# A PNA pass over edge chunks: sums and squares by restarting scans instead of one-hot products

## The chip, the cores and the metric

The kernel runs on one core of a Trainium2 chip. The metric is the device time of one launch in microseconds, the median of several runs.

## The reference

Four graph layers follow each other, each on its own graph aggregation over the same 100,000 edges (6,250 nodes, 128 features, edges sorted by destination): GAT, GCN, PNA and GATv2. The change concerns the third, PNA, and a little of the second. Cut to that:

```python
m = concat([h[dst], h[src]], -1) @ W_pre + b_pre     # one row for each edge
cnt = segment_sum(ones, dst); mean = segment_sum(m, dst) / max(cnt, 1)
sq = segment_sum(m * m, dst) / max(cnt, 1)
std = sqrt(max(sq - mean * mean, 0) + STD_EPS)
lo, hi = segment_min(m, dst), segment_max(m, dst)    # 0 where a node has no edge
agg = concat([mean, lo, hi, std], -1)
out = concat([h, agg, agg * s1, agg * s2], -1) @ W_post + b_post
```

The part `h[src] @ W_pre` is the same for all edges of a source, so the kernel stores it as a table of one row per node (`tab2`) and gathers rows of it; the part of `h[dst]` is added once per node behind the aggregation (`OWN`).

## The kernel before

The edges lie in 782 chunks of 128, the nodes in 49 tiles of 128. A chunk whose edges go into more than one tile is worked once for each of them; chunk and tile together are a step, and there are up to 830, padded to 832, in 104 groups of eight (`GROUPS`). The engines are five instruction streams that wait for each other's semaphores; the order in each is written out by hand.

`moments_pass` is the aggregation of PNA. For each group k:

- GpSimd (lines 2077 to 2094) gathers 8 x 128 rows of `tab2` by index into `G`, a ring of four groups.
- TensorE turns them into `GT` (line 2247), so that edges lie along the free axis, 1,024 of them.
- VectorE runs two scans over `GT` (line 2231), one for the running minimum and one for the running maximum. A mask row from DRAM (`row_start`, loaded by SyncE into `MS` and negated by ScalarE into `MN`, line 2135) lets them start again at the first edge of each node: `XT[c] = op(mask[c] + XT[c-1], GT[c])`.
- TensorE turns `XT` back (line 2256), ScalarE copies it to `XB` (line 2147), and SyncE stores all 1,024 rows of 256 values in `ends2` (line 2116). At the last edge of each node this row holds the node's minimum and maximum.
- For sums and squares, ScalarE builds one-hot matrices `S` of node against edge (lines 2149 to 2158) and squares `G` (line 2140); TensorE multiplies them (lines 2272, 2273) and VectorE adds each step's product to its tile of the accumulator `ACC` (line 2189).

Behind the last gather, GpSimd fetches for the first six tiles the row of each node's last edge (`ends_of_tile`, line 1987, by the indices in `end_idx`, which VectorE works out at the pass's start). `pna_to_gatv2` is the next part: mean and deviation out of `ACC`, minimum and maximum out of the fetched rows, the product with `W_post`, and the tables for GATv2. Each part is a block: the next one's streams start when all five streams of this one have ended.

`sum_pass` is the aggregation of the second layer (GCN), over chunks for the gathers (`chunk_src`) and over steps for the rest. The chunks are padded to 784, of which GpSimd gathers 762. The other 22 are gathered row by row on the queues of SyncE (`SP_CHUNKS`: chunk 71 and every 64th after it) and ScalarE (`rows_by_register`, lines 1846 to 1861), 128 transfers of one row each. GpSimd reports group j as landed when it is three chunks into group j + 1 (line 1877), and waits there for the rows of those queues as well:

```python
pool.wait_ge(rows_in[q][n % 2], rows_until(n))
```

Of the kernel before, what the change touches and what calls it, by code (L numbers as in the profile page):

```python
# [17 lines left out]
P = 128  # L18
D = 128
# [34 lines left out]
PNA_AHEAD = 2  # L54


def whole_program_tensors(nc, ctx):
# [38 lines left out]
    for name, shape, dt in (  # L96
# [12 lines left out]
        ("ends2", ((STEPS + 1) * P, 2 * D), F32),  # L109
# [1687 lines left out]
def sum_pass(nc, g, table, ACC, w):  # L1797
# [5 lines left out]
    with ExitStack() as ctx:  # L1803
# [24 lines left out]
        start = sem("start")  # L1828
        nodes_in = sem("nodes_in")
# [33 lines left out]
        with nc.Block() as block:  # L1863
# [38 lines left out]
            @block.sync  # L1902
            def _(sp):
                clear_retired(g, sp)
                rows_by_register(sp, mybir.EngineType.SP, 0)

            @block.vector
            def _(dve):
# [10 lines left out]

                V.memset(G[:, :, D:AC], 1.0).then_inc(start, 1)  # L1920
# [48 lines left out]
class PnaFinish:  # L1969


    def __init__(self, nc, g, ctx, XR):
        self.nc, self.g = nc, g
        flat = XR[:].rearrange("p t d -> p (t d)")
        ends, own = PNA_RING * PNA_CP * 2 * D, PNA_RING * PNA_CP * D
        self.LH = flat[:, 0:ends].rearrange("p (r u m d) -> p r u m d", r=PNA_RING, u=PNA_CP, m=2)
        self.OWN = flat[:, ends:ends + own].rearrange("p (r u d) -> p r u d", r=PNA_RING, u=PNA_CP)
        self.rd, self.has, self.s1, self.s2 = (flat[:, ends + own + i * TILES:ends + own + (i + 1) * TILES] for i in range(4))
# [7 lines left out]
    def ends_of_tile(self, pool, j, u, t, rows=(STEPS + 1) * P):  # L1986
        pool.indirect_dma_start(out=self.LH[:, j % PNA_RING, u].rearrange("p m d -> p (m d)"), out_offset=None, in_=self.g["ends2"][0:rows, :],
                                in_offset=bass.IndirectOffsetOnAxis(ap=self.g["end_idx"][:, t:t + 1], axis=0)).then_inc(self.lh_in[j % PNA_RING], 16)
# [19 lines left out]
def moments_pass(nc, g, table, extremes, ACC, fin):  # L2008
# [6 lines left out]
    Q = 4  # L2015
    PAIRS = GROUP // 2
    with ExitStack() as ctx:
# [6 lines left out]
        SQ = sb("SQ", [P, 2, GROUP, D])  # L2024
        S = sb("S", [P, 2, GROUP, P])
        MS = sb("MS", [P, 4, SLOTS], BF16)
        MN = sb("MN", [P, 2, SLOTS], BF16)
        XT = sb("XT", [P, 2, 2, SLOTS])
        XB = sb("XB", [P, 2, PAIRS, 2, 2 * D])
        zero = sb("zero", [P, 2 * D])  # L2030
        LOC = sb("LOC", [P, 2, GROUP])
        APART = sb("APART", [P, GROUP, P], BF16)
        GT = ctx.enter_context(nc.psum_tensor(name + "GT", [P, SLOTS], F32))
        BK = ctx.enter_context(nc.psum_tensor(name + "BK", [P, 2, 512], F32))
        OUT = ctx.enter_context(nc.psum_tensor(name + "OUT", [P, 3, 512], F32))
# [8 lines left out]
        tile_base = sb("tile_base", [P, TILES], I32)  # L2044
# [4 lines left out]
        early = fin.ahead(PNA_AHEAD)  # L2049
        for t in range(len(early)):  # L2050
            assert (t + CHUNKS) // GROUP <= GROUPS - 4 - 1
        indexed = sem("indexed")
        based = sem("based")
# [3 lines left out]
        masks_in = [sem(f"masks_in{b}") for b in range(4)]  # L2057
        stored = [[sem(f"stored{c}{q}") for q in range(PAIRS)] for c in range(2)]
        zero_stored = sem("zero_stored")
        stood = sem("p_stood")  # L2060
        start = sem("start")
        loc_in = sem("loc_in")
        apart_done = sem("apart_done")
        gt_done = sem("gt_done")
        mn_done = sem("mn_done")
        scanned = sem("scanned")
        s_done = sem("s_done")
        sq_done = sem("sq_done")
        bk_done = sem("bk_done")
        xb_done = sem("xb_done")  # L2070
        pair_done = sem("pair_done")
        acc_done = sem("acc_done")

        with nc.Block() as block:
            @block.gpsimd
            def _(pool):
                for k in range(GROUPS):
                    if k == 1:
                        pool.iota(tile_base[:], pattern=[[P, TILES]], base=P - 1, channel_multiplier=0).then_inc(based, 1)
                    for s in range(GROUP):  # L2080
                        if k >= Q:
                            if s < 3:
                                pool.wait_ge(pair_done, (k - Q) * PAIRS + s + 1)
                            elif s == 3:
                                pool.wait_ge(gt_done, k - 1)
                            elif s == 4:
                                pool.wait_ge(bk_done, PAIRS * (k - 3) + 2)
                            elif s == 5:
                                pool.wait_ge(pair_done, (k - Q + 1) * PAIRS)
                            elif s == 6:  # L2090
                                pool.wait_ge(xb_done, PAIRS * (k - 3) + 3)
                            else:
                                pool.wait_ge(xb_done, PAIRS * (k - 2))
                        gather_step(g, pool, table[:, :], G[:, k % Q, s, :], k * GROUP + s, gathered[k % Q])
                pool.wait_ge(zero_stored, 16)
                for c in range(2):
                    for q in range(PAIRS):
                        pool.wait_ge(stored[c][q], 16 * (GROUPS // 2 - 2))
                for j, u, t in early:
                    fin.ends_of_tile(pool, j, u, t, (GROUPS - 4) * SLOTS + P)  # L2100

            @block.sync
            def _(sp):
# [3 lines left out]
                def masks(k, b):  # L2107
                    sp.dma_start(MS[:, b, :], g["row_start"][bass.ds(k * SLOTS, SLOTS)].partition_broadcast(P)).then_inc(masks_in[b], 16)

                def body(k, i, b):  # L2110
                    if not (isinstance(k, int) and k >= GROUPS - 4):
                        sp.wait_ge(scanned, 2 * k + 2)
                        masks(k + 4, b)
                    for q in range(PAIRS):
                        sp.wait_ge(xb_done, PAIRS * k + q + 1)
                        sp.dma_start(rows[:, bass.ds(k * GROUP + 2 * q + 1, 2), :], XB[:, b % 2, q]).then_inc(stored[b % 2][q], 16)
                for b in range(4):
                    masks(b, b)
                sp.wait_ge(start, 3)
                sp.dma_start(rows[:, 0, :], zero[:]).then_inc(zero_stored, 16)  # L2120
                in_groups_of_four(sp, body)
# [3 lines left out]
                for c in range(2):  # L2125
                    for q in range(PAIRS):
                        sp.wait_ge(stored[c][q], 16 * (GROUPS // 2))

            @block.scalar
            def _(act):  # L2130
                def minus_masks(k, i, b):

                    wait_alone(act, masks_in[b], 16 * (i + 1), stood)
                    wait_alone(act, scanned, 2 * k - 3, stood)
                    nc.scalar.activation(MN[:, b % 2], MS[:, b, :], ACT.Copy, scale=-1.0).then_inc(mn_done, 1)

                def squares(k, i, b):
                    wait_alone(act, gathered[b], base[b] + 16 * GROUP * (i + 1), stood)
                    wait_alone(act, pair_done, PAIRS * (k - 1), stood)
                    nc.scalar.activation(SQ[:, b % 2], G[:, b], ACT.Square).then_inc(sq_done, 1)  # L2140

                def back(k, i, b):
# [765 lines left out]
```

## Time and profile before

| | |
|---|---|
| median of 3 runs | 4671.6 us (4668.2 to 4674.1) |
| the profiled execution | 4680.3 us |
| its span | 4678.1 us |
| PE, PEld, DVE, ACT, POOL busy | 71%, 61%, 67%, 52%, 70% |
| HBM read, written | 327 MB, 134 MB |
| mean granted clock of TensorE, share of full | 0.743 |

The span runs from the first to the last instruction. In 40 slices of 117 us, the GAT pass lies in slices 1 to 9, the GCN pass in 11 to 18, the PNA pass in 20 to 28 and the GATv2 pass behind slice 31. The granted clock is told as a share of 2.4 GHz; only 0.5 and 1 are levels, other values are means over a stretch. PE, DVE, ACT, POOL and SP are TensorE, VectorE, ScalarE, GpSimd and SyncE; PEld is the loading of weights, a q behind a name is the engine's instruction stream. An operation's idle time is that of its engine just in front of it, and behind `<-` stands what ended it; "issue" is time in which the engine waited for nothing that the profile shows.

### The profile page before, as it was taken

How to read it: one execution, taken by the hardware profiler on the slowest of the kernel's cores; microseconds unless marked ns; L12 is line 12 of the kernel's file. 1: busy time of each engine (PE TensorE's matmuls, PEld its weight loads, DVE VectorE, ACT ScalarE, POOL GpSimd, SP SyncE). 2: the span in 40 equal slices, each digit the busy share in tenths (PEclk: the TensorE clock that was granted, in tenths of full speed). 3: DMA queues.
4: the chain of work that ended last, by engine and by line, in shares of the span. 5: the costliest groups of instructions: out<-in, count | busy, mean ns of one | idle time of the engine just before them, and what ended most of it. 6: DMA issues, size and time to landing. Idle time of an engine off the chain costs nothing. (4 is left out here: it accounts for less than half of the span.)

```text
span 4678.1 us, 85930 instructions
## 1 busy us (share of the span) xinstructions
PE 3306.5 (71%) x21401; PEld 2868.6 (61%) x21401; DVE 3129.2 (67%) x8139; ACT 2444.3 (52%) x5474; POOL 3282.4 (70%) x3485
## 2 busy tenths in 40 slices
PE   4888888887533433344576777777796888888886
PEld 3666666666533333334566677667665777777776
DVE  5888888888533333334577777777656776666676
ACT  4766666664300000000777777777535666666665
POOL 4777777775677777776677777777524777777774
PEclk7555555555756566556899999999997888888887
DMA  7333333332122222221466666666513333333332
GB/s 139 88 88 89 87 87 88 86 88 53 50 55 56 55 56 55 56 54 41 151 188 183 182 185 187 182 186 188 148 57 79 82 82 80 82 81 80 82 81 73
DMA packets 373416, 469.23 MB, mean 100 GB/s; under 512 B 106649, under 2 KB 276655, under 8 KB 372940
## 3 DMA queue, kind: packets, MB, share of 16 engines
q0 software_dynamic: 106944, 224.90, 20.4%
q1 hardware_dynamic: 259046, 236.40, 16.9%
q8 instruction: 194, 3.18, 0.3%
q10 hardware_dynamic: 6950, 2.44, 0.2%
q14 instruction: 282, 2.31, 0.2%
HBM read 327.41 MB, written 134.06 MB: 99 GB/s over the span
## 5 line engine op out<-in xcount | busy, mean ns | idle before, releaser
L891 POOL DMA_INDIRECT e_G<-dr_tab,src_idx x832 | 796.6, 957 | 273.8 <-issue 236.6
L891 POOL DMA_INDIRECT v_G<-dr_tab,src_idx x832 | 794.2, 955 | 254.0 <-issue 246.4
L891 POOL DMA_INDIRECT m_G<-dr_tab,src_idx x832 | 787.1, 946 | 262.4 <-issue 210.3
L1879 POOL DMA_INDIRECT s_G<-dr_tab,chunk_src x762 | 721.0, 946 | 236.3 <-issue 225.6
L1962 PE MATMUL s_OUT<-s_G,s_S 128*128 x1664 | 374.2, 416 | 566.8 <-POOLq L1872 521.7
L1962 PEld LDWEIGHTS s_OUT<-s_G,s_S 128*128 128x128 f32 x1664 | 349.1, 320 | 591.6 <-issue 591.6
L1917 DVE TENSOR_TENSOR ACC<-ACC,s_OUT 128x129 f32 x832 | 241.2, 290 | 599.3 <-PE s_OUT L1962 489.7
L1319 PE MATMUL e_OUT<-e_RH,e_S 128*128 128x144 f32 x1664 | 511.4, 476 | 2.2 <-DVE e_RH L1205 2.2
L2189 DVE TENSOR_TENSOR ACC<-ACC,m_OUT 128x256 f32 x832 | 347.4, 418 | 236.0 <-PE m_OUT L2273 121.2
L2472 ACT COPY f_AT<-r_TP 128x512 f32<-128x512 f32 (+1 forms) x13 | 7.2, 555 | 949.8 <-PE r_TP L2494 949.8
L1319 PEld LDWEIGHTS e_OUT<-e_RH,e_S 128*128 128x128 f32 x1664 | 405.1, 327 | 35.4 <-issue 21.7
L2272 PE MATMUL m_OUT<-m_G,m_S 128*128 128x128 f32 x1664 | 339.2, 287 | 58.7 <-DVE ACC L2189 58.1
L2147 ACT COPY m_XB<-m_BK 128x512 f32<-128x512 f32 x416 | 226.8, 588 | 230.7 <-PE m_BK L2256 227.5
L1660 DVE SCALAR_TENSOR_TENSOR ACC<-ACC,v_R,v_OUT 128x129 f32 x832 | 287.3, 345 | 86.4 <-DVE ACC L1660 3.1
L2273 PE MATMUL m_OUT<-m_SQ,m_S 128*128 128x128 f32 x1664 | 329.4, 280 | 0.0
L1231 DVE TENSOR_TENSOR ACC<-ACC,e_OUT 128x144 f32 x832 | 252.7, 304 | 88.4 <-DVE ACC L1231 2.5
L2272 PEld LDWEIGHTS m_OUT<-m_G,m_S 128*128 128x128 f32 x1664 | 262.3, 199 | 80.0 <-issue 77.5
L2247 PE MATMUL m_GT<-eye,m_G 128*128 128x128 f32 x832 | 132.5, 311 | 243.5 <-DMA m_G<-dr_tab,src_idx 201.3
L1751 PE MATMUL v_OUT<-v_RH,v_S 128*128 128x129 f32 x1664 | 287.2, 325 | 0.8 <-DVE ACC L1660 0.8
L1704 PE MATMUL v_NX<-v_ST,v_XR 128*128 128x128 bf16 x2496 | 258.7, 266 | 13.8 <-DVE v_others L1587 13.5
L1534 ACT COPY v_NXS<-v_NX 128x512 f32<-128x512 f32 x208 | 121.0, 582 | 278.6 <-PE v_NX L1704 273.5
L1078 ACT ACTIVATE e_APART<-iota_row,e_LOC 128x128 bf16<-128x128 f32 x832 | 264.1, 388 | 3.4
(381 smaller groups left out, 8169.2 us busy)
## 6 DMA issues: line engine op xcount, KB each, us to landing
dr_ends<-m_XB SPq DMA_DIRECT2D x416, 256.0 KB, 3.4
e_LR<-dr_row_loc SPq DMA_DIRECT2D x104, 256.0 KB
m_MS<-dr_row_start SPq DMA_DIRECT2D x104, 256.0 KB, 3.3
v_LR<-dr_row_loc SPq DMA_DIRECT2D x104, 256.0 KB
s_G<-dr_tab SPq DMA_DIRECT2D x1408, 0.5 KB
s_G<-dr_tab ACTq DMA_DIRECT2D x1408, 0.5 KB
e_G<-dr_tab,src_idx POOLq DMA_INDIRECT x832
m_G<-dr_tab,src_idx POOLq DMA_INDIRECT x832
```

The lines of the kernel that those rows point to most:

```text
L891: pool.indirect_dma_start(out=out, out_offset=None, in_=table, in_offset=bass.IndirectOffsetOnAxis(ap=g["src_idx"][:, step:step + 1], axis ...
L1078: ins = nc.scalar.activation(APART[:, s, :], g["iota_row"][:], ACT.Square, bias=LOC[:, b, s:s + 1], scale=-1.0)
L1231: V.tensor_tensor(dst, dst, OUT[:, s // 3, (s % 3) * AC:(s % 3 + 1) * AC], ALU.add).then_inc(acc_done, 1)
L1319: nc.tensor.matmul(OUT[:, s // 3, (s % 3) * AC:(s % 3 + 1) * AC], S[:, b % 2, s, :], RH[:, b % 2, s, :], start=True, stop=True).then_inc(m ...
L1660: V.scalar_tensor_tensor(dst, dst, R[:, b % 2, s:s + 1], OUT[:, s // 3, (s % 3) * AC:(s % 3 + 1) * AC], ALU.mult, ALU.add).then_inc(acc_do ...
L1704: ins = nc.tensor.matmul(NX[:, s * P:(s + 1) * P], XR[:, bass.ds(tiles[step], 1), part, :].rearrange("p o d -> p (o d)"), ST[:, b % 2, ste ...
L1751: nc.tensor.matmul(OUT[:, s // 3, (s % 3) * AC:(s % 3 + 1) * AC], S[:, b % 2, s, :], RH[:, s, :], start=True, stop=True).then_inc(mm_done, 1)
L1879: pool.indirect_dma_start(out=G[:, c % (RING * GROUP), 0:D], out_offset=None, in_=table[:, :], in_offset=bass.IndirectOffsetOnAxis(ap=g["c ...
L1962: ins = nc.tensor.matmul(OUT[:, b, s // PER, (s % PER) * AC:(s % PER + 1) * AC], S[:, b, s, :], G[:, bass.ds(slot, 1), :].rearrange("p o c ...
L2189: V.tensor_tensor(dst, dst, OUT[:, q % 3, (s % 2) * 2 * D:(s % 2 + 1) * 2 * D], ALU.add).then_inc(acc_done, 1)
L2272: nc.tensor.matmul(OUT[:, q % 3, lo:lo + D], S[:, c, s, :], G[:, b, s, :], start=True, stop=True)
L2273: ins = nc.tensor.matmul(OUT[:, q % 3, lo + D:lo + 2 * D], S[:, c, s, :], SQ[:, c, s, :], start=True, stop=True)
```

## The change

The pass runs over 98 groups of eight chunks (`PICKS`, the last of six) instead of 104 groups of eight steps. The one-hots, the products, `ACC` and its additions go. Four scans take the place of two: sum (state times `SAME` plus the row), minimum, maximum, and sum of squares, of `SQT`, which ScalarE now squares out of `GT`. `SAME` is 1 where an edge has the same node as the one before it and 0 where it doesn't; ScalarE makes the two masks of the extremes out of it (`UP`, `DOWN`). A stored row has 512 values, and the next part fetches all four quantities with it (`ENDS`), so `mean` and `sq` are read from there.

The row `row_same` is made in `sum_pass`: SyncE loads `dst` and the last node of each chunk, VectorE compares neighbours at k == 2, and SyncE stores the result.

```diff
-        ("ends2", ((STEPS + 1) * P, 2 * D), F32),
+        ("row_same", (SPAD * P,), BF16),
+        ("ends2", ((PICKED + 1) * P, 4 * D), F32),
...
@@ sum_pass, SyncE
                 clear_retired(g, sp)
+                nodes = w["dst"]
...
+                sp.wait_ge(dst_clear, 2)
+                sp.dma_start(DST[:, 0:blocks, :], nodes[0:blocks * P * P].rearrange("(k p e) -> p k e", p=P, e=P)).then_inc(dst_in, 16)
...
+                sp.dma_start(BEFORE[1:P, 0:1], lasts[0:P - 1, :], allow_slow_non_contiguous=True).then_inc(dst_in, 16)
...
+                sp.wait_ge(same_done, 2)
+                sp.dma_start(g["row_same"].rearrange("(k p e) -> p k e", p=P, e=P), SAME[:]).then_inc(same_out, 16)
                 rows_by_register(sp, mybir.EngineType.SP, 0)
+                sp.wait_ge(same_out, 16)
@@ sum_pass, VectorE
+                V.memset(DST[:], -1).then_inc(dst_clear, 1)
+                V.memset(BEFORE[:], -1).then_inc(dst_clear, 1)
...
                     if not (isinstance(k, int) and k == 0):
                         add(k - 1, 1 - b)
+                    if k == 2:
+                        dve.wait_ge(dst_in, 16 * 6)
+                        V.tensor_copy(DSTF[:], DST[:]).then_inc(dst_float, 1)
+                        V.tensor_copy(BEFOREF[:], BEFORE[:]).then_inc(dst_float, 1)
+                        dve.wait_ge(dst_float, 2)
+                        V.tensor_tensor(SAME[:, :, 1:P], DSTF[:, :, 1:P], DSTF[:, :, 0:P - 1], ALU.is_equal).then_inc(same_done, 1)
+                        V.tensor_tensor(SAME[:, :, 0:1], DSTF[:, :, 0:1], BEFOREF[:].unsqueeze(2), ALU.is_equal).then_inc(same_done, 1)
@@ moments_pass, GpSimd
+                for k in range(PICKS):
+                    wait(pool, gt_done, k - Q + 1)
+                    for c in range(k * GROUP, min((k + 1) * GROUP, CHUNKS)):
+                        pool.indirect_dma_start(out=G[:, k % Q, c % GROUP, :], out_offset=None, in_=table[:, :],
...
-                        pool.wait_ge(stored[c][q], 16 * (GROUPS // 2 - 2))
-                for j, u, t in early:
-                    fin.ends_of_tile(pool, j, u, t, (GROUPS - 4) * SLOTS + P)
+                        pool.wait_ge(stored[c][q], 16 * (PICKS // 2))
+                for j, u, t in fin.ahead(PNA_AHEAD):
+                    fin.ends_of_tile(pool, j, u, t)
@@ moments_pass, ScalarE
+                def back(k, m):
+                    for h in range(2):
+                        n = halves(k, m) + h
+                        act.wait_ge(bk_done, n + 1)
+                        if m == 0 and k >= 2:
+                            for q in (2 * h, 2 * h + 1):
+                                act.wait_ge(stored[k % 2][q], 16 * (k // 2))
+                        nc.scalar.copy(XB[:, k % 2, 4 * h:4 * h + 4, m, :], BK[:, n % BANKS, :].rearrange("p (s d) -> p s d", s=4)).then_inc(xb_done, 1)
...
+                for k in range(PICKS):
+                    for m in range(PARTS):
+                        back(k, m)
+                    if k + 2 < PICKS:
+                        squares(k + 2)
+                        resets(k + 2)
@@ moments_pass, VectorE
+                    for m, (keep, rows, joined, op) in enumerate((
+                            (same, GT[:, c], ALU.mult, ALU.add), (UP[:, c], GT[:, c], ALU.add, ALU.min),
+                            (DOWN[:, c], GT[:, c], ALU.add, ALU.max), (same, SQT[:, c], ALU.mult, ALU.add))):
...
+                        V.tensor_tensor_scan(out=XT[:, c, m, :], data0=keep, data1=rows,
+                                             initial=XT[:, 1 - c, m, SLOTS - 1:SLOTS], op0=joined, op1=op).then_inc(scanned, 1)
@@ moments_pass, TensorE
+                for k in range(PICKS):
+                    for m in range(PARTS - 1):
+                        turn_back(k, m)
+                    if k + 2 < PICKS:
+                        turn(k + 2)
+                    turn_back(k, PARTS - 1)
@@ pna_to_gatv2, VectorE
+                    dve.wait_ge(lh_in[j % RING], 16 * sum(st.width(i) for i in range(j % RING, j + 1, RING)))
+                    V.tensor_tensor(mean(j), mean(j), by_tile(rd, j), ALU.mult).then_inc(meaned, 1)
```

The order on SyncE at the start of `sum_pass`, before. `s_INDEX` holds the source indices of its chunks; the last row is the first of its 1,408 row transfers:

```order
L1902 UNCONDITIONAL_BRANCH
L199 ISA x28
L1849 DMA s_INDEX<-in_src_dram 1x128 x11
L1857 TENSOR_LOAD s_INDEX
L1861 ISA
L1861 DMA s_G<-dr_tab 1x128
```

And now, with what each row waits for:

```order
L1921 DMA s_DST<-in_dst_dram 128x6x128 [waits s_dst_clear]
L1922 DMA s_DST<-in_dst_dram 13x128
L1924 DMA s_DST<-in_dst_dram 1x32
L1925 DMA s_BEFORE<-in_dst_dram 127x1
L1926 DMA s_BEFORE<-in_dst_dram 128x5x1
L1928 DMA s_BEFORE<-in_dst_dram 14x1
L1931 DMA dr_row_same<-s_SAME 128x7x128 [waits s_same_done]
L1861 DMA s_INDEX<-in_src_dram 1x128 x11
L1869 TENSOR_LOAD s_INDEX [waits s_sp_index_in]
L1873 ISA
L1873 DMA s_G<-dr_tab 1x128
```

Seven transfers and a wait for VectorE (`s_same_done`) stand in front of the index loads; the row transfers follow as before.

VectorE in a group of `moments_pass`, before (the order calls a scan SCALAR_TENSOR_TENSOR; the last two rows come eight times):

```order
L2231 SCALAR_TENSOR_TENSOR m_XT<-m_MN,m_XT,m_GT 128x1024
L156 TENSOR_LOAD rows
L2231 SCALAR_TENSOR_TENSOR m_XT<-m_MS,m_XT,m_GT 128x1024
L2189 ISA
L2189 TENSOR_TENSOR ACC<-ACC,m_OUT 128x256
```

And now, where `XR3n` is the memory in which `SQT` lies:

```order
L2235 SCALAR_TENSOR_TENSOR m_XT<-m_SAME,m_XT,m_GT 128x1024
L2235 SCALAR_TENSOR_TENSOR m_XT<-m_UP,m_XT,m_GT 128x1024
L2235 SCALAR_TENSOR_TENSOR m_XT<-m_DOWN,m_XT,m_GT 128x1024
L2235 SCALAR_TENSOR_TENSOR m_XT<-m_SAME,m_XT,XR3n 128x1024
L2235 SCALAR_TENSOR_TENSOR m_XT<-m_SAME,m_XT,m_GT 128x1024
```

Two scans and eight additions became four scans, and the next group's follow at once.

TensorE between two turns of `m_G`, before (the pair `m_OUT` comes 16 times a group):

```order
L2272 MATMUL m_OUT<-m_G,m_S 128x128
L2273 MATMUL m_OUT<-m_SQ,m_S 128x128
L2247 MATMUL m_GT<-eye,m_G 128x128 x8
L2256 MATMUL m_BK<-eye,m_XT 128x128 x8
L2272 MATMUL m_OUT<-m_G,m_S 128x128
L2273 MATMUL m_OUT<-m_SQ,m_S 128x128
L2272 MATMUL m_OUT<-m_G,m_S 128x128
```

And now, from the start of the pass:

```order
L2245 MATMUL m_GT<-eye,m_G 128x128 x16
L2264 MATMUL m_UPTO<-m_digits,m_not_later 128x147
L2264 MATMUL m_UPTO<-m_digits,m_all_ones 128x147
L2255 MATMUL m_BK<-eye,m_XT 128x128 x24
L2245 MATMUL m_GT<-eye,m_G 128x128 x8
L2255 MATMUL m_BK<-eye,m_XT 128x128 x32
```

Two groups are turned ahead, the products are gone, and a group has 8 transposes in and 32 back.

## Rows read from the trace of the kernel before

**Rows 1.** The page: busy time of each engine, and the granted clock in 40 slices.

```profile
PE 3306.5 (71%) x21401; PEld 2868.6 (61%) x21401; DVE 3129.2 (67%) x8139; ACT 2444.3 (52%) x5474; POOL 3282.4 (70%) x3485
...
PEclk7555555555756566556899999999997888888887
```

**Rows 2.** All gathers of the PNA pass (one line's instructions): duration min/median/max, first and last start.

```profile
L891 POOL DMA_INDIRECT m_G<-dr_tab,src_idx x832: 941/947/1063, 2285.1 to 3324.7; - x167
```

**Rows 3.** Timeline at the start of the next part: start us, duration us, engine.

```profile
3348.62 0.56 DVE L2731 TENSOR_TENSOR ACC<-ACC,XR3n 128x384 f32<-128x384 f32 x1 [0.54 <-PEq L2074]
```

**Rows 4.** Groups of the PNA pass, 2270 to 3380 us: busy us, mean ns, idle before.

```profile
L891 POOL DMA_INDIRECT m_G<-dr_tab,src_idx x832 | 787.1, 946 | 262.4 <-issue 210.3 <-PE m_BK L2256 15.9 <-PE m_OUT L2273 13.7
L2189 DVE TENSOR_TENSOR ACC<-ACC,m_OUT 128x256 f32 x832 | 347.4, 418 | 236.0 <-PE m_OUT L2273 121.2 <-DVE ACC L2189 55.7 <-issue 0.2
...
L2231 DVE TENSOR_TENSOR_SCAN m_XT<-m_MN,m_XT,m_GT 128x1024 f32<-128x1024 bf16 x104 | 243.4, 2340 | 7.1 <-PE m_GT L2247 6.1 <-ACT m_MN L2135 0.8 <-issue 0.3
...
L2147 ACT COPY m_XB<-m_BK 128x512 f32<-128x512 f32 x416 | 226.8, 588 | 230.7 <-PE m_BK L2256 227.5 <-issue 1.4
...
L2135 ACT ACTIVATE m_MN<-m_MS 128x1024 bf16<-128x1024 bf16 x104 | 111.1, 1069 | 0.0
L2140 ACT ACTIVATE m_SQ<-m_G 128x1024 f32<-128x1024 f32 x104 | 108.3, 1042 | 0.0
```

**Rows 5.** All gathers of the GCN pass, as rows 2.

```profile
L1879 POOL DMA_INDIRECT s_G<-dr_tab,chunk_src x762: 943/947/1063, 1238.4 to 2191.4; - x191
```

**Rows 6.** Timeline of one group of the PNA pass.

```profile
2701.15 1.07 ACT L2147 COPY m_XB<-m_BK 128x512 f32<-128x512 f32 x2
...
2703.91 2.34 DVE L2231 TENSOR_TENSOR_SCAN m_XT<-m_MN,m_XT,m_GT 128x1024 f32<-128x1024 bf16 x1
...
2704.42 0.94 POOL L891 DMA_INDIRECT m_G<-dr_tab,src_idx  x1 [0.30 <-issue]
...
2706.16 2.32 DVE L2231 TENSOR_TENSOR_SCAN m_XT<-m_MS,m_XT,m_GT 128x1024 f32<-128x1024 bf16 x1
```

**Rows 7.** Timeline of TensorE alone, 3110 to 3126 us.

```profile
3117.31 1.94 PE L2247 MATMUL m_GT<-eye,m_G 128*128 128x128 f32 x8 [2.94 <-DMA m_G<-dr_tab,src_idx]
3119.05 1.61 PE L2256 MATMUL m_BK<-eye,m_XT 128*128 128x128 f32 x8
...
3121.39 1.04 PE L2256 MATMUL m_BK<-eye,m_XT 128*128 128x128 f32 x8
```

**Rows 8.** DMA, 2400 to 3200 us: packets, MB, share; size, us to landing.

```profile
q1 hardware_dynamic: 98443, 104.68, 40.2%
q0 software_dynamic: 20450, 41.92, 20.7%
...
dr_ends<-m_XB SPq DMA_DIRECT2D x320, 256.0 KB, 3.4
```

**Rows 9.** Windows: us, busy us of PE, PEld, DVE, ACT, POOL, clock, DMA share, GB/s.

```profile
2275.00:2280.00 5.00, 3.80 (x35) 3.60 (x33) 1.58 (x3) 2.20 (x6) 0.97 (x2) 1.00 0.95 302
2400.00:3200.00 800.00, 579.20 (x4478) 549.21 (x4477) 619.08 (x797) 620.59 (x1280) 604.83 (x641) 0.93 0.61 184
```

**Rows 10.** Timeline at the first landing of the PNA pass.

```profile
2293.99 0.95 POOL L891 DMA_INDIRECT m_G<-dr_tab,src_idx  x1 [0.30 <-issue]
...
2296.61 1.97 PE L2247 MATMUL m_GT<-eye,m_G 128*128 128x128 f32 x8 [9.68 <-DMA m_G<-dr_tab,src_idx]
```

**Rows 11.** Timeline at the start of the GCN pass.

```profile
1239.63 3.22 SPq L1849 DMA_DIRECT2D s_INDEX<-in_src_dram  x11
...
1244.86 36.91 SPq L1861 DMA_DIRECT2D s_G<-dr_tab  x72
...
1266.86 3.31 DVE L1917 TENSOR_TENSOR ACC<-ACC,s_OUT 128x129 f32 x8
```

**Rows 12.** Windows around rows 7, columns as rows 9.

```profile
3117.00:3120.00 3.00, 2.69 (x13) 2.72 (x14) 1.58 (x4) 0.38 (x1) 2.27 (x3) 0.50 0.46 135
3120.00:3123.00 3.00, 2.60 (x22) 2.39 (x21) 1.16 (x3) 2.11 (x5) 2.39 (x3) 0.97 0.62 186
```

More of the change, by code:

```diff
@@ L54 @@
 PNA_AHEAD = 2
+ROWS_INDEXED = 10
 def whole_program_tensors(nc, ctx):
@@ L1974, in __init__ @@
         flat = XR[:].rearrange("p t d -> p (t d)")
[L1975 to L1978, printed above, removed]
+        own = PNA_RING * PNA_CP * D
+        self.ENDS = ctx.enter_context(nc.sbuf_tensor("ENDS", [P, PNA_RING, PNA_CP, 4, D], F32))
+        self.OWN = flat[:, 0:own].rearrange("p (r u d) -> p r u d", r=PNA_RING, u=PNA_CP)
+        self.rd, self.has, self.s1, self.s2 = (flat[:, own + i * TILES:own + (i + 1) * TILES] for i in range(4))
+        self.spare = flat[:, own + 4 * TILES:]
         self.lh_in = [ctx.enter_context(nc.semaphore(f"lh_in{b}")) for b in range(PNA_RING)]
@@ L2105, in _, with same @@
                 rows = extremes.rearrange("(s p) c -> p s c", p=P)
[L2107 to L2113, printed above, removed]
-                    for q in range(PAIRS):
[L2115 to L2121, printed above, removed]
+                def same(k):
+                    sp.dma_start(SAME[:, k % 4, :], g["row_same"][k * SLOTS:(k + 1) * SLOTS].partition_broadcast(P)).then_inc(same_in[k % 4], 16)
+                for k in range(4):
+                    same(k)
+                sp.wait_ge(start, 4)
+                sp.dma_start(rows[:, 0, :], zero).then_inc(zero_stored, 16)
+                for k in range(PICKS):
+                    if k + 4 < PICKS:
+                        sp.wait_ge(scanned, PARTS * (k + 1))
+                        same(k + 4)
+                    for q in range(PAIRS):
+                        sp.wait_ge(xb_done, halves(k, PARTS - 1) + q // 2 + 1)
+                        sp.dma_start(rows[:, k * GROUP + 2 * q + 1:k * GROUP + 2 * q + 3, :],
+                                     XB[:, k % 2, 2 * q:2 * q + 2].rearrange("p s m d -> p s (m d)")).then_inc(stored[k % 2][q], 16)
                 for j in range(PNA_RING):
@@ L2137, in squares @@
[L2137 to L2142, printed above, removed]
-                    for q in range(PAIRS):
-                        wait_alone(act, bk_done, PAIRS * k + q + 1, stood)
-                        if not (isinstance(k, int) and k < 2):
-                            wait_alone(act, stored[b % 2][q], 16 * (2 * i + b // 2), stood)
-                        nc.scalar.copy(XB[:, b % 2, q], BK[:, q % 2, :].rearrange("p (s c) -> p s c", s=2)).then_inc(xb_done, 1)
@@ L2221, in _ @@
                 fin.factors_of_counts(dve, chain, logs)
[L2223 to L2225 removed]
+                for k in range(PICKS):
+                    c = k % 2
+                    same = SAME[:, k % 4, :]
+                    dve.wait_ge(same_in[k % 4], 16 * (k // 4 + 1))
                     dve.wait_ge(gt_done, k + 1)
[L2227 to L2236 removed]
@@ L2288, in _ @@
+                pe.wait_ge(start, 4)
+                turn(0)
+                turn(1)
                 pe.wait_ge(indexed, 3)
@@ L2675, in turn @@
                     wait(pe, hp_in, t - 1)
-                    for a, part in enumerate((mean[:, t, :], LH[:, j % RING, u, 0, :], LH[:, j % RING, u, 1, :], sq[:, t, :])):
-                        ins = nc.tensor.transpose(st.TP[:, t % 2, a * P:(a + 1) * P], part, g["eye"][:])
+                    for a in range(4):
+                        ins = nc.tensor.transpose(st.TP[:, t % 2, a * P:(a + 1) * P], ENDS[:, j % RING, u, a, :], g["eye"][:])
                     ins.then_inc(p_turned, 1)
```

273 lines of the change are left out of this document (106 added, 167 removed).

## Prediction

> **What bounds the kernel now.** I read the page first, then the groups of instructions of the PNA pass, then its gathers alone, then the timeline of a few groups. The page says that TensorE is busiest over the whole span, 71% [rows 1]; that mean decides nothing here. The pass lasts from 2285.1 us (first gather) to 3348.6 us (first VectorE instruction of the part behind it) [rows 2, 3]. In it GpSimd issues 832 gathers, and its idle time is put down to "issue" for 210 of 262 us [rows 4]. First and last gather start 1039.6 us apart, over 831 steps: 1.251 us each, or 10.01 us for a group of eight [rows 2]. The timeline has the same step: 0.94 us of work, 0.30 us of issue [rows 6]. So the descriptors of the gathers set the pace from end to end. VectorE is busy for 243 + 241 + 347 us and ScalarE has waits of 230 us in front of its copies alone [rows 4]; both could go faster, and neither would help. The GCN pass has the same shape: 762 gathers over 953 us, 1.252 us each [rows 5].
>
> **The gathers.** The change gathers 782 chunks where 832 steps were gathered. 50 x 1.251 = 62.6 us leave the path, if nothing else in a group comes to need more than 10.01 us. So every engine has to be priced per group of the new pass.
>
> - VectorE: four scans of 128x1024, no additions. One lasts 2.32 to 2.34 us; two in a row start 2.25 us apart [rows 6]. Four take 9.0 us. The two new kinds multiply and add instead of adding and taking an extreme, and the fourth reads SBUF where the others read PSUM; no row has these. Taken as equal; were each 2.34 with no overlap, 9.4 us. Both are under 10.01. The 832 additions (0.418 us each) go, and with them a wait.
> - ScalarE: eight copies at 0.535 us (two in 1.07) [rows 6], a square at 1.04, two resets at 1.07, priced as the negated mask was [rows 4]: 4.3 + 1.0 + 2.1 = 7.5 us. The one-hots go. It was priced from SBUF reads; the copies from PSUM show that this costs a few tens of ns.
> - TensorE: 8 + 32 transposes instead of 56 instructions. At the full clock eight take 1.04 us with their tail, at the low one 1.94 [rows 7], 0.11 and 0.21 us apart: 4.5 or 8.6 us a group.
> - SyncE: five DMA issues a group, as before, each a fraction of a us.
> - Transfers: a row stored grows from 1 to 2 KB. Over 800 us of the pass the hardware queue moved 104.7 MB in 40.2% of 16 engines, 20.3 GB/s an engine, the gathers 41.9 MB in 20.7%, 15.8 GB/s [rows 8]. A new group moves 2.36 MB in stores and masks and 0.52 MB in gathers: (116 + 33)/16 = 9.3 us. This is the narrowest margin, 93% of the group's time, and 288 GB/s where 184 flowed; 302 GB/s was reached in one stretch at a share of 0.95 [rows 9]. If a 2 KB packet is cheaper per byte than two of 1 KB, it is 8 us; if the engines lose a tenth to each other, it is over 10.
>
> All stay under 10.01 us, so the gathers go on setting the pace and VectorE now waits for them. I take -62.6 us.
>
> **The end of the pass** is longer. Before, the rows of the first six tiles were fetched right behind the last gather, since they needed only early stores; the last gather began at 3324.7 and VectorE began the next part 23.9 us later [rows 2, 3]. Now a tile's sums come only from these rows, and GpSimd waits for the last store before it fetches. From the last gather's start: landing 2.6 us (started 2293.99, transposes at 2296.61) [rows 10], transposes 1.9, an earlier group's last quantity, whose two copies stand between them and the squares, 1.5, squares 1.0: 7.0. The scans of the group before end at about +9; four more, +18.0; transposes and two copies back 2.6, +20.6. Each store is now 512 KB; one of 256 KB took 3.4 us [rows 8], so the last two take some 2.5 us fixed and 3.5 us for 1 MB at 302 GB/s: +26.6. Six fetches at 1.25 and the end of the block: +34.6. Against 23.9 that is +10.7 us. Bounds: +4 if the group before ends early and the stores land in 3.4 us, +18 if the queues are full. Once the next part runs, TensorE's transposes and products lead there as before; 49 fetches at 1.25 us are 61 us beside some 150.
>
> **The GCN pass** gets work that looks free and isn't. SyncE issues six loads of `dst`, then waits until VectorE has compared neighbours, which happens behind the additions of its second group, and only then starts its own gathering by registers. VectorE ends those additions at 1266.86 + 3.31 = 1270.2 us [rows 11]; two operations of 128x896, priced as ScalarE's 128x1024 square of 1.04 us [rows 4], and two tiny ones end at about 1272.7. SyncE's index loads started at 1239.6 [rows 11] and now start at about 1273: 33 us late. Its first chunk (number 71) takes 128 row transfers at 0.513 us (72 in 36.9 [rows 11]), so it was issued at 1310.5 and will be at 1344, landed at 1346. GpSimd reports this chunk ahead of its 75th gather, due at 1238.4 + 74 x 1.252 = 1331. It is the pacing engine and waits in line: +14.5 us. The next of SyncE's chunks is due 62 gathers (78 us) later and takes it 66, so the lateness isn't felt twice. ScalarE's queue starts as before. The scattered 4-byte loads have 30 us to land behind this; the bound is 0 (SyncE is let go early) to +25 (they land later than the additions end).
>
> **Sum.** -62.6 + 10.7 + 14.5 = -37.4 us. From the profiled execution's 4680.3 us (span 4678.1, 2.2 outside) that is 4642.9; the median of the runs is 8.7 us below the profiled one, so 4671.6 - 37.4 = 4634 us.
>
> **Rivals.**
>
> *The clock stays low.* The new pass has nothing but transposes. At 1.2 GHz TensorE needs 8.6 us a group and is chained to ScalarE: while that squares and makes resets (3.2 us), three banks let it prepare three of eight halves; then 0.65 us, five halves at 0.86, a turn of 1.7, a tail of 0.9 follow: 10.7 us. 98 x 0.7 = 69 us, giving 4703, slower than before. It decides from 10.4 us a group. Against it: after a pause, TensorE did 16 transposes and nothing else from 3117.31 [rows 7], at a granted clock of 0.50, and from 3120 on it was 0.97 [rows 12]. At the low clock the new TensorE would be nearly always busy, so it rises again; it will also fall in each group's pause. I expect a mean between 0.6 and 0.9, absorbed by 2 us of slack. The Trainium skill (TensorE: Matmul & The Clock Gate, Part 4: PE-mode transpose) says that the full clock "doesn't engage" for transposes, since they don't count as busy in the same way; by that rule the time would be the 4703 just worked out. The trace speaks against the rule. Chance 0.07.
>
> *The transfers bind.* The same 9.3 us with a tenth or more lost: 10.6 us a group, +58 us, 4692, slower. From 10.4 on the gain is gone. For it: the stores come in bursts of 2 MB and read-side packets wait among them. Against: ring buffers of four groups, and shares of about 1 were held for microseconds. The Trainium skill (DMA: Bandwidth & Descriptors, Specifications) gives about 358 GB/s per core for HBM; by that a group's 2.88 MB would need an estimated 8.1 us and this rival would be out. No row here reaches that rate. Chance 0.17.
>
> *SyncE's lateness doesn't cost.* Then 4671.6 - 51.9 = 4620. Chance 0.10.
>
> *Scans slower than taken:* beyond 2.5 us each VectorE leads; 2.55 gives 10.2 a group, +19 us, 4653. Chance 0.06. The forecast itself: 0.60.
>
> **Numbers.** 0.2% (9 us) is about what a measurement of this kernel can tell from no change. Forecast 4634, its own range 4622 to 4652. The range for 8 in 10 reaches from 4614 (no GCN wait, the short end) to 4690 (most of the transfers' case). Faster: 0.60 + 0.10 + 0.06 and a part of the transfers' case, 0.78; same 0.06; slower 0.16.
>
> **What would show it.** Gathers of the PNA pass 1.25 us apart and 977 us from first to last; VectorE waiting for m_GT; a DMA share near 0.9; a pause of some 14 us in GpSimd's gathers near 1331 us with the share put down to rows or to the queue; the next part's first VectorE work some 35 us behind the last gather. Gathers further apart than 1.27 us in the pass, or VectorE without a pause, would make the prediction wrong.

## The result and the profile after

The changed kernel takes **4791.8 us** (median of 4 runs, 4787.1 to 4793.9); beside it on the same chip the kernel before took 4672.9 us. The ratio is 1.0254, with a 95% interval of 1.0236 to 1.0272: slower by 119 us, where 38 us less had been forecast.

The profiled executions differ by 113.7 us of span (4791.8 against 4678.1). Cut at the same events, in us:

| stretch | before | after | difference | forecast |
|---|---|---|---|---|
| up to the first gather of the GCN pass | 1238.4 | 1239.1 | +0.7 | 0 |
| from there to the first gather of the PNA pass | 1046.7 | 1060.3 | +13.6 | +14.5 |
| first to last gather of the PNA pass | 1039.6 | 1121.1 | +81.5 | -62.6 |
| last gather to VectorE's first work on the next part | 23.9 | 43.4 | +19.5 | +10.7 |
| the rest | 1329.5 | 1327.9 | -1.6 | 0 |

All gathers of both passes, as [rows 2, 5]: duration min/median/max in ns, first and last start in us.

```profile
L2113 POOL DMA_INDIRECT m_G<-dr_tab,chunk_src x782: 940/944/3005, 2299.4 to 3420.5; - x196
...
L1891 POOL DMA_INDIRECT s_G<-dr_tab,chunk_src x762: 938/944/1142, 1239.1 to 2207.3; - x191
```

The median gather of the PNA pass is as short as before, but the longest took 3.0 us, and the steps are 1121.1 / 781 = 1.435 us apart instead of 1.251. The groups of instructions of the pass (2299 to 3421 us: busy us, mean ns, idle before), as [rows 4], show that GpSimd waited for nobody:

```profile
L2113 POOL DMA_INDIRECT m_G<-dr_tab,chunk_src x782 | 884.0, 1130 | 247.2 <-issue 238.1 <-POOLq L2415 9.1
...
L2171 ACT COPY m_XB<-m_BK 128x512 f32<-128x512 f32 x760 | 409.3, 602 | 412.3 <-PE m_BK L2255 409.4 <-issue 0.6
L2235 DVE TENSOR_TENSOR_SCAN m_XT<-m_SAME,m_XT,m_GT 128x1024 f32<-128x1024 bf16 x97 | 227.1, 2341 | 224.7 <-PE m_BK L2255 224.4 <-issue 0.2
L2235 DVE TENSOR_TENSOR_SCAN m_XT<-m_SAME,m_XT,XR3n 128x1024 f32<-128x1024 bf16 x96 | 223.2, 2325 | 0.0
...
L2245 PE MATMUL m_GT<-eye,m_G 128*128 128x128 f32 x776 | 151.6, 360 | 234.1 <-DMA m_G<-dr_tab,chunk_src 223.6 <-DVE m_XT L2235 10.1
```

The gathers alone are busy for 884.0 us where 832 of them took 787.1 [rows 4]. Over the pass VectorE stands still for 225 us in front of the first scans of the groups, TensorE for 224 us in front of m_GT, waiting for a gather to land. Counted through the timeline of the pass, 96 gathers last 1.8 us or more, one in nearly each of the 98 groups, and all together last 145 us longer than at 0.95 us each. Together with the forecast that is -62.6 + 145 = +82.4 us, beside the +81.5 measured. The timeline says when they occur (start us, duration us, engine; the first lines are the start of the GCN pass, the others one group of the PNA pass):

```profile
1273.41 0.39 SPq L1931 DMA_DIRECT2D dr_row_same<-s_SAME  x1
1273.84 3.51 SPq L1861 DMA_DIRECT2D s_INDEX<-in_src_dram  x11
...
1330.57 0.94 POOL L1891 DMA_INDIRECT s_G<-dr_tab,chunk_src  x1 [0.30 <-DMA s_G<-dr_tab]
1348.98 0.94 POOL L1891 DMA_INDIRECT s_G<-dr_tab,chunk_src  x1 [17.46 <-issue]
...
2700.14 2.32 DVE L2235 TENSOR_TENSOR_SCAN m_XT<-m_DOWN,m_XT,m_GT 128x1024 f32<-128x1024 bf16 x1
2700.50 0.94 POOL L2113 DMA_INDIRECT m_G<-dr_tab,chunk_src  x1 [0.30 <-issue]
2701.74 0.94 POOL L2113 DMA_INDIRECT m_G<-dr_tab,chunk_src  x1 [0.30 <-issue]
2702.38 2.32 DVE L2235 TENSOR_TENSOR_SCAN m_XT<-m_SAME,m_XT,XR3n 128x1024 f32<-128x1024 bf16 x1
2702.99 2.46 POOL L2113 DMA_INDIRECT m_G<-dr_tab,chunk_src  x1 [0.30 <-issue]
...
2707.32 3.13 SPq L2142 DMA_DIRECT2D dr_ends<-m_XB  x4
...
2715.92 2.33 DVE L2235 TENSOR_TENSOR_SCAN m_XT<-m_SAME,m_XT,XR3n 128x1024 f32<-128x1024 bf16 x1
...
2716.99 2.00 POOL L2113 DMA_INDIRECT m_G<-dr_tab,chunk_src  x1 [0.30 <-issue]
```

The fourth scan (its rows are in XR3n, SBUF) ends at 2704.70; the gather that GpSimd began at 2702.99 ends at 2705.45, 0.75 us later. In the next lines the scan ends at 2718.25 and the gather at 2718.99, again 0.74 us later, though that gather started 1.1 us into the scan and not 0.6. So what is fixed is the distance from the scan's end, not the gather's length. Over the pass, 97 gathers start inside a fourth scan and 96 of them are long; the other starts 0.04 us into it. 505 start inside one of the three scans whose rows are in PSUM (m_GT) while no fourth scan is under way, and the longest of them takes 0.955 us. Nor is any long of the 93 that start inside a one-hot comparison of the GCN pass before (at most 0.962 us): its s_NODES is a PSUM tensor.

The timeline of the kernel before already had this, behind the part that the prediction looked at: VectorE's subtractions of two SBUF tensors at the start of the GATv2 pass, and the gathers beside them (two of six, and one behind them).

```profile
3582.51 1.09 DVE L1583 TENSOR_TENSOR v_XR<-XR3n,v_XR 128x896 bf16<-128x896 f32 x1
3584.52 1.08 DVE L1583 TENSOR_TENSOR v_XR<-XR3n,v_XR 128x896 bf16<-128x896 f32 x1
...
3582.62 1.79 POOL L891 DMA_INDIRECT v_G<-dr_tab,src_idx  x1 [0.30 <-issue]
3584.72 1.70 POOL L891 DMA_INDIRECT v_G<-dr_tab,src_idx  x1 [0.30 <-issue]
...
3594.74 0.95 POOL L891 DMA_INDIRECT v_G<-dr_tab,src_idx  x1 [0.30 <-issue]
```

Each of the six gathers begun beside such a subtraction ends 0.82 us behind it (3584.72 + 1.70 against 3584.52 + 1.08); with the subtractions over, a gather takes 0.95 us again. Two inputs in SBUF are not needed for it. In the changed kernel's GCN pass VectorE's conversion of `dst` (s_DSTF<-s_DST, 128x896, one input, in SBUF) runs from 1271.42 to 1272.04 us, and the one gather begun inside it, at 1271.71, takes 1.14 us and ends 0.82 us behind it. Every gather of the four passes that takes 1.1 us or more, in both kernels' traces, began inside an instruction of VectorE that reads no rows from PSUM (for one of them, inside a scan of which the initial value alone lies there).

### The profile page after: what moved, and what is told of

Same layout as the page of the kernel before. It is cut to its first block and busy times, and to the rows that moved or that the text cites. A ratio compares the mean times of both kernels' runs of the same rounds, so it can differ in the third digit from the quotient of the medians.

```text
span 4791.8 us, 79159 instructions
## 1 busy us (share of the span) xinstructions
PE 3212.9 (67%) x19497; PEld 2744.2 (57%) x19497; DVE 3210.8 (67%) x7496; ACT 2330.2 (49%) x4887; POOL 3374.4 (70%) x3434
## 5 line engine op out<-in xcount | busy, mean ns | idle before, releaser
L2113 POOL DMA_INDIRECT m_G<-dr_tab,chunk_src x782 | 884.0, 1130 | 247.2 <-issue 238.1
L2255 PE MATMUL m_BK<-eye,m_XT 128*128 128x128 f32 x3136 | 529.6, 335 | 248.0 <-ACT m_XB L2171 237.7
L2255 PEld LDWEIGHTS m_BK<-eye,m_XT 128*128 128x128 f32 x3136 | 469.8, 177 | 290.7 <-ACT m_XB L2171 260.7
L2171 ACT COPY m_XB<-m_BK 128x512 f32<-128x512 f32 x784 | 421.9, 603 | 418.2 <-PE m_BK L2255 415.3
L2235 DVE TENSOR_TENSOR_SCAN m_XT<-m_SAME,m_XT,m_GT 128x1024 f32<-128x1024 bf16 x98 | 229.4, 2341 | 227.8 <-PE m_BK L2255 227.4
L2245 PE MATMUL m_GT<-eye,m_G 128*128 128x128 f32 x784 | 153.0, 360 | 237.3 <-DMA m_G<-dr_tab,chunk_src 226.9
L2245 PEld LDWEIGHTS m_GT<-eye,m_G 128*128 128x128 f32 x784 | 124.4, 188 | 266.0 <-issue 187.4
L1551 ACT ACTIVATE v_RH<-v_G,v_PW 128x129 f32<-128x129 f32 x832 | 255.2, 389 | 3.8 <-ACT v_PW L1547 0.4
```

Of the source, the lines that this page charges most:

```text
L1551: nc.scalar.activation(RH[:, s, :], G[:, b, s, 0:AC], ACT.Copy, scale=PW[:, s:s + 1]).then_inc(rh_done, 1)
L2113: pool.indirect_dma_start(out=G[:, k % Q, c % GROUP, :], out_offset=None, in_=table[:, :], in_offset=bass.IndirectOffsetOnAxis(ap=g["chunk ...
L2171: nc.scalar.copy(XB[:, k % 2, 4 * h:4 * h + 4, m, :], BK[:, n % BANKS, :].rearrange("p (s d) -> p s d", s=4)).then_inc(xb_done, 1)
L2245: ins = nc.tensor.transpose(GT[:, k % 2, s * P:(s + 1) * P], G[:, k % Q, s, :], g["eye"][:])
L2255: ins = nc.tensor.transpose(BK[:, n % BANKS, s * P:(s + 1) * P], XT[:, k % 2, m, (4 * h + s) * P:(4 * h + s + 1) * P], g["eye"][:])
```

## The experiments

The **port theory**: a gather that GpSimd begins while VectorE runs an instruction with two inputs in SBUF is held until that instruction ends. The Trainium skill (SBUF — State Buffer, Who interferes with whom) has this as a rule: such an instruction of VectorE "contends with a GpSimd instruction that reads SBUF", through a port that the two share, and the later one waits. The trace agrees, with 96 of 97. The same section reports that `tensor_tensor` did not stall a DMA in a probe, and gives as an inferred reason that making descriptors needs the port's write side. Here the measurement says otherwise: six of six gathers are held beside subtractions, which are of that kind. The port theory's rivals are the **transfer theory** (the 2 MB bursts of stores fill the queues and hold up the gathers' descriptors; the long gathers lie near them in the timeline) and the **chain theory** (TensorE and ScalarE, at a granted clock of 0.77 in the pass, set the group). The first four kernels and the eleventh were measured once each; beside the first four the kernel before took 4680.1 us. Their differences are tens of us, where the four runs of the changed kernel lie within 7.

**1. The rows of the fourth scan from PSUM.**

```
- (DOWN[:, c], GT[:, c], ALU.add, ALU.max), (same, SQT[:, c], ALU.mult, ALU.add))):
+ (DOWN[:, c], GT[:, c], ALU.add, ALU.max), (same, GT[:, c], ALU.mult, ALU.add))):
```

TensorE's next turn waits for that scan too.

> The changed kernel, but the fourth scan of a group reads its rows from PSUM (m_GT) where it read the squares from SBUF. ScalarE still makes the squares; they are not summed, so the sum of squares is left out. Everything else, stores and transfers too, stays. Port theory (a gather that GpSimd begins while VectorE runs a scan with both inputs in SBUF is held until that scan ends): no gather over 1.0 us, 10.0 us a group, first to last gather 977 us where it was 1121, the end of the pass some 5 us shorter, 4640 in all (-145 to -155). Transfer theory (2 MB of stores a group fill the queues and hold up the gathers' descriptors): unchanged, 4792 within 10. Chain theory (TensorE and ScalarE at the low clock set the group): unchanged, 4792.

Measured: 4642.6 us. All gathers of the pass:

```profile
L2113 POOL DMA_INDIRECT m_G<-dr_tab,chunk_src x782: 940/944/1070, 2294.8 to 3269.9; - x196
```

No gather is long, and first and last are 975.1 us apart, 146.0 less than in the changed kernel. The window from 2450 to 3250 us (columns as [rows 9]) shows the transfers at full load meanwhile:

```profile
2450.00:3250.00 800.00, 504.00 (x3198) 450.21 (x3197) 722.43 (x322) 569.64 (x880) 604.64 (x642) 0.81 0.87 289
```

289 GB/s at a share of 0.87, and the gathers keep their pace. The changed kernel moved only 251 GB/s in the same window: its transfers were slowed by the gathers, not the reverse. The chain theory is out too: TensorE and ScalarE have the same work as in the changed kernel, at a granted clock of 0.80 over the pass, and the time falls by 149 us.

**2. Half the bytes stored.**

```
- rows[:, k * GROUP + 2 * q + 1:k * GROUP + 2 * q + 3, :], XB[:, k % 2, 2 * q:2 * q + 2]
+ rows[:, k * GROUP + 2 * q + 1:k * GROUP + 2 * q + 3, :], XB[:, k % 2, 2 * q:2 * q + 2, 0:2]
```

The rows in DRAM and the fetches are 1 KB too.

> The changed kernel, but of a row stored only the first two of the four quantities (1 KB of 2 KB) are stored and fetched back; the maximum and the sum of squares are scanned and copied as before and then left out. Port theory: one stretched gather in each group as before, 1.43 to 1.44 us from gather to gather; only the end of the pass is shorter by 2 to 5 us: 4785 to 4792. Transfer theory: the share of the DMA engines falls from 0.74 to some 0.5, most of the stretching goes, 4640 to 4700. Chain theory: unchanged.

Measured: 4785.5 us. The gathers and the window:

```profile
L2113 POOL DMA_INDIRECT m_G<-dr_tab,chunk_src x782: 941/947/3001, 2297.9 to 3417.9; - x196
```

```profile
2450.00:3250.00 800.00, 465.23 (x2772) 415.19 (x2772) 630.49 (x279) 499.28 (x766) 630.46 (x557) 0.80 0.56 160
```

At 160 GB/s the pass takes the same 1120.0 us with the same long gathers. The transfer theory is out for the pass. The bytes do count at its end: from the last gather to the next part it is 34.9 us, where the changed kernel has 43.4.

**3. A second scan from SBUF.**

```
- (UP[:, c], GT[:, c], ALU.add, ALU.min)
+ (UP[:, c], SQT[:, c], ALU.add, ALU.min)
```

> The changed kernel, but the second scan (the minimum) reads the squares in SBUF too; minima of the squares stand where minima of the values are due. Same instructions, same transfers. Port theory: two stretched gathers in each group, another 1.3 to 1.5 us each: first to last gather 1250 to 1270 us, 4920 to 4940. Transfer and chain theories: unchanged, 4792 within 10.

Measured: 4971.8 us, more than expected by 32 us.

```profile
L2113 POOL DMA_INDIRECT m_G<-dr_tab,chunk_src x782: 940/944/3013, 2296.5 to 3601.1; - x196
```

192 gathers are held (96 at each of the two scans), again with their ends 0.75 us behind the scan's, and first and last are 1304.6 us apart: +183.5. The direction and the place are the port theory's; the size is not 1.5 but 1.9 us a group. The hold depends on how far into the scan a gather starts, and with two such scans a group the gathers released by the one meet the next early (they last 1.45 us too long on average at the second scan, 1.98 at the fourth): 2707.86 and 2708.01 us are the starts of scan and gather in one case, and that gather took 2.92 us.

**4. The kernel before, with one scan from SBUF.**

```
- V.tensor_tensor_scan(out=XT[:, c, m, :], data0=mask, data1=GT[:],
+ V.tensor_tensor_scan(out=XT[:, c, m, :], data0=mask, data1=GT[:] if m == 0 else FLAT,
```

> The kernel before, but its second scan (the maximum) reads a constant of 128x1024 f32 in SBUF where it read m_GT in PSUM; the maxima are left out. No store and no transfer changes. Port theory: one stretched gather in each of 104 groups, +1.4 to 1.5 us each: first to last gather 1180 to 1195 us where it was 1040, 4815 to 4830. Transfer and chain theories: unchanged, 4672 within 10.

Measured: 4830.1 us.

```profile
L891 POOL DMA_INDIRECT m_G<-dr_tab,src_idx x832: 941/947/3004, 2283.7 to 3472.6; - x167
```

First to last gather 1188.9 us, +149.3 against [rows 2]. 102 gathers are held, in a kernel that has none of the change's stores, transposes or resets: this measures the disputed cost by itself, 149.3 / 104 = 1.44 us a group.

**5. The GCN wait undone.**

```
-                sp.wait_ge(same_done, 2)
-                sp.dma_start(g["row_same"]..., SAME[:]).then_inc(same_out, 16)
                 rows_by_register(sp, mybir.EngineType.SP, 0)
+                sp.wait_ge(same_done, 2)
+                sp.dma_start(g["row_same"]..., SAME[:]).then_inc(same_out, 16)
```

> The changed kernel, but SyncE gathers its rows of the GCN pass first and waits for the comparisons and stores row_same behind them, so it no longer stands still before its first row. If that wait is the 14.3 us by which the PNA pass begins later: the pause of 17 us in GpSimd's gathers near 1331 us goes, the GCN pass is 14 to 15 us shorter, 4777 in all. If instead the six loads or the copies of dst on VectorE cost it: no change, 4792. The PNA pass keeps its stretched gathers by every theory.

Measured: 4772.0 us (5 runs, 4769.4 to 4774.5), 19.8 below the changed kernel. The GCN pass's gathers:

```profile
L1891 POOL DMA_INDIRECT s_G<-dr_tab,chunk_src x762: 940/944/1108, 1235.3 to 2186.7; - x191
```

From first to last 951.4 us where the changed kernel has 968.2: 16.8 us of the 19.8, and there is no pause near 1331. The six loads and the comparisons cost nothing. Some 3 us lie elsewhere (the end of the PNA pass is 2.4 us shorter).

**6. The squares in PSUM.** A form that leaves nothing out. m_GT keeps its four banks (of 512 f32), the squares get two (one buffer), the copies back two where they had three, and the ranks of the counts lie in the squares' banks before the first square. The squares of group k+1 are made while VectorE scans m_GT of group k, and their scan comes first in a group:

```
+ ORDER = (3, 0, 1, 2)
- (same, GT[:, c], ...), (UP[:, c], ...), (DOWN[:, c], ...), (same, SQT[:, c], ALU.mult, ALU.add)
+ (same, SQT[:], ALU.mult, ALU.add), (same, GT[:, c], ...), (UP[:, c], ...), (DOWN[:, c], ...)
```

> The changed kernel with the squares in two PSUM banks (one buffer) and their scan first in a group; the copies back have two banks where they had three. Nothing is left out. Port theory: no gather over 1.1 us, 10.0 us a group, first to last gather 977 us, 4640 in all (within 10), some 0.7% faster than the kernel before. Rival: with two banks the chain of transposes and copies sets the group, 10.5 us and gathers waiting on TensorE, about 4690. Transfer theory: gathers as stretched as they were, 4792.

Measured: 4680.0 us (11 runs), ratio to the kernel before 1.0017 (1.0008 to 1.0026). The gathers are 979.8 us from first to last and none is long; but from the last of them to the next part it is 75.1 us. The timeline shows why:

```profile
2700.50 1.02 ACT L2163 ACTIVATE m_SQT<-m_GT 128x1024 f32<-128x1024 f32 x1
...
2701.70 2.35 DVE L2237 TENSOR_TENSOR_SCAN m_XT<-m_SAME,m_XT,m_SQT 128x1024 f32<-128x1024 bf16 x1 [1.18 <-PE m_GT L2247]
...
2711.94 2.35 DVE L2237 TENSOR_TENSOR_SCAN m_XT<-m_SAME,m_XT,m_SQT 128x1024 f32<-128x1024 bf16 x1 [1.18 <-PE m_GT L2247]
```

Groups are 10.24 us apart on VectorE, 10.0 on GpSimd: VectorE falls behind until GpSimd is as far ahead as its four buffers let it be, and pays at the end. The idle time is put down to PE, but the scan starts 0.18 us behind the end of ScalarE's squares, which stood behind two copies. The port theory's gathers came, its time didn't; the total lies nearer the rival's, but it is the squares that were late, not the two banks.

**7 and 8. Undoing the GCN wait on top of it, and fetching the first six tiles early on top of both.** The edit of 8:

```
- pool.wait_ge(stored[c][q], 16 * (PICKS // 2))
+ pool.wait_ge(stored[c][q], 16 * (PICKS // 2 - 2))
- fin.ends_of_tile(pool, j, u, t)
+ fin.ends_of_tile(pool, j, u, t, (PICKS - 4) * SLOTS + P)
```

> The two edits before this one together. If they are independent: 14 to 15 us below the one with the squares in PSUM, 4626, 1.0% faster than the kernel before. If the GCN wait is taken up elsewhere: no difference to that one.

> As the one before, and GpSimd fetches the rows of the first six tiles right behind its last gather, waiting for all stores but those of the last four groups, and from those rows alone, as the kernel before did; that the ends of these tiles lie there holds for the edges of this input. The next part then starts when the last stores have landed: its first VectorE work some 33 us behind the last gather where it was 41 to 43, 8 to 10 us less, 4617. If it is the landing of the last stores plus a fixed part that counts and the fetches lay beside it: no difference.

Measured: 4665.1 us (11 runs, ratio 0.9985, 0.9976 to 0.9994), 14.9 below the sixth, and 4655.6 us (5 runs), 9.6 below that; each saving comes out on top of the one before it, as expected. Both are against a sixth kernel 40 us slower than expected, so the totals miss theirs; so does the start of the next part, 63.5 us behind the last gather instead of 33, because VectorE still runs late.

**9. The squares one place earlier.**

```
- if m == 3 and k + 1 < PICKS: squares(k + 1)
+ if m == 2 and k + 1 < PICKS: squares(k + 1)
```

> The kernel with the squares in PSUM, but ScalarE makes the next group's squares ahead of the third quantity's copies, not behind them. In the trace of that kernel each group's first scan started 0.2 us behind the end of the squares and 1.2 us behind the scan before it, and the groups were 10.24 us apart. If that wait is what cost the 40 us beyond the 4640 expected: groups 10.0 us apart, set by the gathers, 4640 within 10. If a wait on the transposes or the copies takes its place (two banks instead of three): 4665 to 4690.

Measured: 4648.0 us (5 runs, 4646.5 to 4653.9), ratio 0.9951 (0.9937 to 0.9964). The gathers are 976.0 us from first to last, and the next part begins 47.1 us behind the last one where it was 75.1. The wait on the squares was what the sixth kernel had lost.

**10. All three.**

> The one before with the GCN store moved behind SyncE's rows and the first six tiles fetched early, as in the two kernels before. Independent savings of 15 and 10 us: 4615 within 10, 1.2% faster than the kernel before. If the early fetch only paid because VectorE ran late: 4625.

Measured: **4619.7 us** (4 runs, 4615.2 to 4621.8), ratio to the kernel before 0.9890 (0.9875 to 0.9905). That is 1.1% below the kernel before. Its early fetch rests on where the edges of this input end, as its expectation says; the ninth kernel with the GCN edit alone, which asks nothing of the input, was not run.

**11. The fourth scan in quarters**, squares still in SBUF.

```
+ for p in range(4):
+     q = slice(p * SLOTS // 4, (p + 1) * SLOTS // 4)
+     V.tensor_tensor_scan(out=XT[:, c, m, q], data0=keep[:, q], data1=rows[:, q], ...
```

> The changed kernel, squares still in SBUF, but the fourth scan is four scans of 128x256, each taking up where the one before ended. Nothing is left out. Port theory, if the port is held for one instruction: a gather is held until the end of a quarter, no gather over 1.6 us, stretching of 0.3 to 0.7 us a group where it was 1.5: first to last gather 1010 to 1045 us, 4675 to 4720. If VectorE keeps the port through instructions that follow each other closely, or if it is the total of VectorE's work that counts: 1120 us or more, 4792 to 4850.

Measured: 4682.0 us. The gathers, and a group in the timeline:

```profile
L2114 POOL DMA_INDIRECT m_G<-dr_tab,chunk_src x782: 940/944/1370, 2292.1 to 3304.1; - x196
```

```profile
2700.02 3.09 DVE L2243 TENSOR_TENSOR_SCAN m_XT<-m_SAME,m_XT,XR3n 128x256 f32<-128x256 bf16 x4
2700.62 0.94 POOL L2114 DMA_INDIRECT m_G<-dr_tab,chunk_src  x1 [0.30 <-issue]
2701.87 1.21 POOL L2114 DMA_INDIRECT m_G<-dr_tab,chunk_src  x1 [0.30 <-issue]
```

147 gathers are held, but for 36 us in all instead of 145: GpSimd gets in between two instructions. (Each quarter waits for the one before by a semaphore.) The cut costs VectorE 0.8 us a group (3.09 us for the four against 2.32) and still recovers 110 of 4791.8 us, with no bank of PSUM.

## Why the prediction was wrong

**The step that failed** is the sentence on VectorE: the fourth scan "reads SBUF where the others read PSUM; no row has these. Taken as equal". Its own duration was taken right (2.325 us). What it does to GpSimd was priced at nothing. The argument held that every engine under 10.01 us a group leaves the gathers alone; the gathers could be slowed by an engine that was not even busy all the time. The term of -62.6 became +81.5; the 144 us between them are the held gathers. The kernel with the rows in PSUM shows it from the other side: one operand moved, and 4642.6 us come out where the forecast had 4634, inside its own range of 4622 to 4652. Against the 4680.1 us beside it that is -37.5, almost the -37.4 of the sum, and in part luck: the end of the pass is 7.0 us longer than forecast, and against it stand gathers 1.9 us and a GCN pass 0.9 us shorter than forecast and a start that is 3.9 us shorter, which is no term of the forecast. The row that would have warned was in the trace: the same answer that gave [rows 2] has, in its next line, a longest gather of 1793 ns for the GATv2 pass, and the lines shown above say beside what; for the GAT pass it has 2787 ns.

**The gathers' count and pace.** 50 fewer at 1.25 us each: right once nothing holds them (975.1 us measured, 977 forecast).

**The end of the pass**, forecast +34.6 us behind the last gather, is 43.4, and 41.5 in the first experiment. There the scans of the group before ended at +11.5 (forecast +9), the last scan at +20.5 (+18.0), the last copy at +22.3 (+20.6); the first fetch began at +30.3 (+26.6) and the next part at +41.5 (+34.6). Each step was right in kind and short by 1 to 3 us; the fetches to the next part took 11.2 us instead of 8. That is inside the bounds given for the term (+4 to +18 against 17.6), outside them by 1.5 us for the changed kernel itself.

**The GCN wait**, +14.5, was right: SyncE's index loads start at 1273.84, GpSimd stands still for 17 us behind the gather at 1330.57, the pass is longer by 13.6, and undoing it gives 16.8 back. The rival in which this lateness is free is out.

**The transfers** were priced nearly right (0.87 of the engines and 289 GB/s in the first experiment's kernel, where 93% and 288 GB/s were forecast), and do not bind. That rival and the one in which the scans are slower than 2.5 us are out.

**The clock.** It was 0.77 in the pass, inside the 0.6 to 0.9 forecast, and eight transposes took 1.06 us in some groups and 1.94 in others. The rule cited from the Trainium skill (TensorE: Matmul & The Clock Gate, Part 4: PE-mode transpose), that the full clock doesn't engage for transposes, is contradicted here as by the rows before.

**The observations named.** Gathers further apart than 1.27 us were named as what would make the prediction wrong, and did. The chances were 0.78 for faster; the time lies 102 us above the range.

## What to carry to other kernels

When an instruction's operand moves between PSUM and SBUF, ask what it does to the other engines and not only to itself: with two inputs in SBUF, VectorE holds up the gathers that GpSimd begins meanwhile; such a gather ends 0.75 to 0.82 us behind VectorE's instruction, where it would have ended 0.94 us behind its own start. Where GpSimd's gathers set the pace, keep one input of every long VectorE instruction in PSUM, or cut it into short ones. And look at the longest instruction of the engine that sets the pace, in every part of the program, not only at its median: a few long ones in a part that is not being changed can show what a change will do everywhere.

## What was not expected of the hardware

- The hold itself: 96 of 97 gathers begun inside a two-SBUF-input scan were long, none of 505 begun inside a scan with its rows in PSUM. The end of a held gather is fixed at 0.75 us behind a scan and 0.82 us behind a subtraction. It is the instruction's record on GpSimd that is stretched, and with it everything behind it in line: the next gather begins 0.30 us behind its end, as always.
- Whichever comes first goes first, and it is decided within some 65 ns. Gathers that began 1 to 65 ns into such a scan were not held (one in the changed kernel and in the second experiment, five in the third, six in the fourth); from 67 ns on all were. In the first case it is the scan that is longer, by about the time by which it had begun earlier: 2.365 us with a gather 44 ns into it and 2.389 us with one at 65 ns, where 2.325 us is usual, as if it had waited for the gather.
- GpSimd gets its turn between instructions of VectorE that follow each other (in the quarters 147 held for 0.25 us each), also without a pause between them: in the kernel before, VectorE's next instruction with two inputs in SBUF (line 1579) began at 3585.52 us, before the subtraction shown had ended at 3585.60, and the gather still ended 0.82 us behind that subtraction.
- The page names the engine whose record ended last as the releaser: it blamed TensorE for waits that ended with ScalarE's squares (the sixth kernel), and no view shows GpSimd's hold as a wait at all. It shows only as a longer instruction.
